# Splitting the turning of the summed deltas: the down layer's half behind the gate product, the up layer's behind the value product

**Profile.** How to read it: one execution, slowest core, us unless ns; L and a number is a source line. 1 busy time by engine, 2 the same in 40 slices (tenths; PEclk the granted TensorE clock), 3 DMA queues, 4 the chain that set the end, 5 groups by cost and what they waited for, 6 DMA issues and landing times.

```text
span 948.3 us, 13789 instructions
## 1 busy us (share of the span) xinstructions
PE 937.0 (99%) x5266; PEld 465.8 (49%) x5266; DVE 675.4 (71%) x1030; ACT 437.5 (46%) x800; POOL 53.3 (6%) x53
## 2 busy tenths in 40 slices
PE   9999989999999999999999999999999999999998
PEld 7555544444444444444444444444444444445486
DVE  5778887767877687767877687857877684256766
ACT  6898676214742166214642166213742255114343
POOL 1000000000000000000000000000000000000564
PEclk9999999999999999999999999999999999999999
DMA  8899543664446443664447543664446534320584
GB/s 286 230 223 218 166 154 98 167 170 147 120 129 177 151 136 98 167 177 144 116 131 182 141 140 101 174 172 145 111 125 181 151 91 140 103 72 29 179 309 178
DMA packets 118810, 145.36 MB, mean 153 GB/s; under 512 B 51796, under 2 KB 57432, under 8 KB 118232
## 3 DMA queue, kind: packets, MB, share of 16 engines
q1 hardware_dynamic: 118744, 144.48, 53.1%
HBM read 112.72 MB, written 20.97 MB: 141 GB/s over the span
## 4 chain that ended last, share of the span: by engine, by line
PE 93%; ACT 3%; DVE 2%; DMA 1%; issue 1%; SPq 0%; DVEq 0%; ACTq 0%
PE bank L1081 22%; PE bank L1082 22%; PE bank L1083 22%; PE bank L1181 10%; PE bank L1140 6%; PE bank L1191 1%; PE bank L1323 1%; PE bank L1314 1%; PE bank L1061 1%; PE bank L1344 1%; PE bank L1346 1%; PE bank L1345 1%; DMA xn<-in_x 1%; PE bank L1353 1%; PE bank L1354 1%
## 5 line engine op out<-in xcount | busy, mean ns | idle before, releaser
L1081 PE MATMUL bank<-x_split,w_hi 128*128 128x512 f16 x1016 | 385.7, 380 | 0.0
L1082 PE MATMUL bank<-x_split,w_hi 128*128 128x512 f16 x1016 | 385.6, 380 | 0.0
L1083 PE MATMUL bank<-x_split,w_lo 128*128 128x512 f16 x1016 | 385.4, 379 | 0.0
L822 DVE STREAM_TRANSPOSE delta_reg<-delta_reg 128x512 f32<-128x512 f32 x256 | 262.5, 1108 | 54.2 <-DMA delta_reg<-in_L_cond_Wdu 20.2
L636 ACT ACTIVATE g<-h 128x512 f32<-128x512 f32 x128 | 80.6, 630 | 309.6 <-DVE h L918 309.6
L1083 PEld LDWEIGHTS bank<-x_split,w_lo 128*128 128x128 f16 x1016 | 99.5, 98 | 120.2 <-issue 0.6
L1081 PEld LDWEIGHTS bank<-x_split,w_hi 128*128 128x128 f16 x1016 | 99.6, 98 | 119.6 <-issue 7.1
L1082 PEld LDWEIGHTS bank<-x_split,w_hi 128*128 128x128 f16 x1016 | 99.5, 98 | 113.5 <-issue 0.5
L918 DVE SCALAR_TENSOR_TENSOR h<-bank,desc,g 128x512 f32<-128x512 f32 x128 | 93.2, 728 | 83.6 <-issue 57.4
L620 ACT ACTIVATE g<-bank,desc 128x512 f32<-128x512 f32 x128 | 87.5, 684 | 115.5 <-PE bank L1083 115.2
L1181 PE MATMUL bank<-wqT,qreg 128*128 128x512 fp8e4 x448 | 101.3, 379 | 0.0
(11 more groups left out here) (175 smaller groups left out, 631.3 us busy)
## 6 DMA issues: line engine op xcount, KB each, us to landing
delta_reg<-in_L_cond_Wdd SPq DMA_DIRECT2D x128, 256.0 KB, 2.9
delta_reg<-in_L_cond_Wdu SPq DMA_DIRECT2D x128, 256.0 KB, 2.9
qreg<-in_L_cond_up_w SPq DMA_DIRECT2D x32, 256.0 KB, 4.7
xr<-in_x SPq DMA_DIRECT2D x30, 256.0 KB, 3.7
x_scratch<-xr SPq DMA_DIRECT2D x30, 256.0 KB, 3.2
xn<-in_x SPq DMA_DIRECT2D x7, 1024.0 KB, 5.9
h<-in_L_cond_down_w SPq DMA_DIRECT2D x4, 1024.0 KB, 7.7
delta_reg<-in_L_cond_down_w SPq DMA_DIRECT2D x8, 512.0 KB, 4.7
```

What stands on the lines that cost most here:

```text
L822: dve.transpose(natT[:, t, k, :, :].rearrange("p a (r e) -> p e a r", e=4), nat[:, v % HALVES, :]).then_inc(nat_turned, 1)
L1081: pe.matmul(bank[:, :], w_hi[:, k, cols], xh[:, par, k, :], start=(k == 0), stop=False)
L1082: pe.matmul(bank[:, :], w_hi[:, k, cols], xl[:, par, k, :], start=False, stop=False)
L1083: mm = pe.matmul(bank[:, :], w_lo[:, k, cols], xh[:, par, k, :], start=False, stop=(k == KD - 1))
```

**Starting point.**

| what | value |
|---|---|
| time, median of 3 runs | 948.66 us (947.7 to 949.74) |
| the profiled execution's own time | 950.06 us |
| its span in the trace | 948.3 us |
| TensorE busy | 937.0 us (99%) |
| VectorE busy | 675.4 us (71%) |
| ScalarE busy | 437.5 us (46%) |
| TensorE's share of the chain that ended last | 93% |
| mean granted clock of TensorE | 0.998 |

**Reference program.**

```python
scale = cond @ norm_w.T + 1.0
h = x * (scale[:, None, :] * jax.lax.rsqrt(ms + EPS))
val, gate = jnp.split(h @ up_w.T, 2, axis=-1)
h = val * jax.nn.gelu(gate, approximate=False)
x = act_quant(h) @ weight_quant(down_w).T + x

dWd = ((h_lang @ Wdd.T + bdd) * 0.1).reshape(B, BN, D)
dWu = ((h_lang @ Wdu.T + bdu) * 0.1).reshape(B, D, BN)
down = jax.nn.relu(jnp.einsum('bld,bnd->bln', x, Wd + dWd) + bd)
up = jnp.einsum('bln,bdn->bld', down, Wu + dWu) + bu
return x + up
```

**Modification.**

`turn_deltas` becomes two functions with the same instructions, waits and semaphore counts. The down layer's half stays between the gate product and the value product; the up layer's half stands behind the value product, ahead of the slot's down product.

```diff
-            def turn_deltas(b):
+            def turn_delta_down(b):
                 if b == 0:
                     pe.wait_ge(delta_back, 16 * NB * (2 + KD))
                     pe.wait_ge(stage_full, GROUPS + 1)
...
                 for k in range(KD):
                     mm = pe.transpose(HY[:, k * P:(k + 1) * P], delta_d[:, b, k * P:(k + 1) * P], identf[:, :])
                 mm.then_inc(delta_turned, 1)
+
+            def turn_delta_up(b):
                 if b > 0:
                     pe.wait_ge(layers_ready, 2 * b)
                 for k in range(KD):
...
                     if last and 10 <= j < 14:
-                        turn_deltas(j - 10)
+                        turn_delta_down(j - 10)
...
                         pe.matmul(TA[:, 0:1], ones[:, :], wtot[:, 0:1], start=True, stop=True).then_inc(ta_full, 1)
+                    if last and 10 <= j < 14:
+                        turn_delta_up(j - 10)
                     if not first and j == 0:
                         spread_scales(c - 1)
```

**Forecast.** The prediction took TensorE, busy 99% of the span, to bound the kernel where the change acts. Two holes of 0.62 us close, 1.24 us: 948.66 - 1.24 = 947.4 us, range 946.3 to 948.9.

**After the run.** Run time stayed within half a per cent, down by 0.18%.

| | before | after |
|---|---|---|
| time, median of 11 runs each | 948.69 us (947.7 to 949.85) | 946.81 us (945.54 to 948.38) |
| ratio of the times | | 0.9982, 95% interval 0.9974 to 0.9990 |
| span of the profiled run | 948.3 us | 943.8 us |
| TensorE busy | 937.0 us | 933.3 us |
| TensorE's share of the chain that ended last | 93% | 95% |

The kernel is 0.18% faster, between 0.10% and 0.26%. The two spans differ by 4.5 us, much more than the medians: the trace before is of an execution of 950.06 us, above all eleven timed, and the trace after is of the fastest of its eleven, 945.54 us. Of the 4.5 us, 3.31 us lie ahead of slot 10, where the two kernels run the same instructions.

The account below looks back on a forecast made before the run.

Parts of the forecast that it names:

- The wait that is taken away: Slots 12 and 13, last chunk: TensorE's wait for VectorE's reading of bank TB goes, 0.62 us each, 1.24 us together.
- The room at the new place: Slot 12: moved transposes come at about 844.18, 2.1 us after TB is free; batch 3's reader isn't held up.
- The value product's earlier start: In the changed slots the value product starts about 0.44 us earlier, which VectorE doesn't need.
- The way to the other side: Four more product-transpose changes each expose a weight load, freed time returns as VectorE waits: about 949.4 us; slower 0.05.
- The gain reaches the end: Behind the changed slots the stages follow TensorE, so the 1.24 us should reach the end nearly whole.
- The size: Whole kernel: a gain of 1.24 us from two closed holes of 0.62 us, 948.66 to 947.4 us.
- the likeliest verdict of the forecast: Whole kernel: no change, within 0.2% (1.9 us), chance 0.78; faster by over 0.2% 0.17, slower 0.05.

**Why the prediction was right.**

**The main cause.** A slot is the work on 128 hidden features: a gate product, a value product and, in slots 9 to 12, a down product. TensorE had stood still in slots 12 and 13 of the last chunk, 0.62 us each time, because it came to a PSUM bank (TB) that VectorE was still reading for the batch before. Moving the up layer's transposes behind the value product let TensorE do 2.6 us of work first, and both holes closed. The stretch from slot 9's down product to the end took 132.2 us before and 131.0 us after: 1.2 us, the two holes.

**The wait that is taken away: right.** It was put at 0.62 us in each of two slots, from the distance of starts: eight transposes had taken 1.50 us where the same eight take 0.88 without a wait. Slot 12 went from 10.13 to 9.51 us, exactly this. The trace's own figure for the wait is 0.41 us, counted from the modelled end of the transposes before (841.15 + 0.60 = 841.75) to 842.16. By the starts the up layer's transposes came at 842.16 instead of 841.15 + 0.44 = 841.59, 0.57 us late, and took 0.49 us instead of 0.44. With the transposes moved only in the two slots that had waited, the stretch was 130.9 us, all of the gain; with them moved only in the two slots that had not, it was 132.15 us, none of it.

**The room at the new place: right.** TensorE was to come 2.1 us after the bank was free. It came 2.08 us after (840.87 against 838.79). VectorE's reading of batch 3 was not held up.

**The value product's earlier start, of which VectorE was said to have no need: of no value, but the reason is wrong.** VectorE's multiplication in slot 12 did wait for the value product, 2.22 us before and 1.15 us after. It comes 1.07 us earlier in its slot, 0.62 and 0.44 us, and nothing is gained by this, because TensorE sets the pace: where only the slots without a hole had the new order, the stretch stayed at 132.15 us.

**Nothing paid for more changes between products and transposes: right.** The way to the other side was that each such change would expose a weight load, with a time of 949.4 us that was given without a working. A slot with the transposes split takes 9.51 us, one with all eight together 9.51 us as well, and the wait for VectorE did not come back.

**The gain reaches the end: right.** This was argued from TensorE being busy for 99% of the span. The run with both halves ahead of the gate product shows it with a dose nearly seven times as large: holes of 8.2 us against none, and a stretch of 139.15 us against 130.9 to 131.0.

**The size: 1.24 us forecast, 1.9 us between the two medians.** The ratio's interval, 0.9974 to 0.9990, means 0.9 to 2.5 us and holds the forecast. It also holds 0.9980, so that the likeliest verdict of the forecast, a change within 0.2%, came out at 0.18% owes something to luck. The prediction did not say that stretches ahead of the change differ from run to run by more than its whole gain. In the two traces they differ by 3.31 us. The first product starts at 16.64 us in one and at 14.87 in the other, 1.77 us. The other 1.55 us lie in the second chunk, where TensorE waits 2.9 us for VectorE in both; these are TensorE's transposes behind that wait and the first products after them, before:

```profile
131.97 1.03 PE L1075 MATMUL bank<-identb,xr 128*128 128x128 bf16 x8 [2.85 <-DVE xr L813]
132.80 0.63 PE L1081 MATMUL bank<-x_split,w_hi 128*128 128x512 f16 x1
133.23 0.63 PE L1082 MATMUL bank<-x_split,w_hi 128*128 128x512 f16 x1
```

and after:

```profile
130.21 0.62 PE L1075 MATMUL bank<-identb,xr 128*128 128x128 bf16 x8 [2.87 <-DVE xr L813]
130.67 0.38 PE L1081 MATMUL bank<-x_split,w_hi 128*128 128x512 f16 x1
130.88 0.38 PE L1082 MATMUL bank<-x_split,w_hi 128*128 128x512 f16 x1
```

The products start 0.43 us apart in the first and 0.21 in the second. The stretches of 2 us around them (busy time and instructions of TensorE, granted clock, share and GB/s of the DMA), before:

```profile
132.00:134.00 2.00, 2.00 (x11) 0.50 0.00 0
134.00:136.00 2.00, 2.00 (x8) 0.71 0.09 22
```

and after:

```profile
132.00:134.00 2.00, 2.00 (x11) 1.00 0.08 4
134.00:136.00 2.00, 2.00 (x11) 1.00 0.77 219
```

The granted clock had fallen to 0.50, the level of 1.2 GHz, behind that wait, and was back at 2.4 GHz some 3 us later; in the other trace it didn't fall. Of the runs timed beside the four experiments, 21 of 27 of the kernel before have a mean granted clock below 1.000, and 5 of 11 of the changed kernel. All of this lies 680 us ahead of the changed code.

The six traces together speak against a tie to the edit. The first product starts between 14.87 and 16.64 us in them. From there to slot 9's down product it is 797.9 to 798.5 us in the four whose clock did not fall behind the wait, 799.45 us before, and 800.58 us with both halves behind the value product, the other trace whose clock fell (why it took 1.1 us more than the kernel before is open). That kernel has the gain as well, and its slot 9 still comes as late as before (816.00 against 816.09).

With the transposes moved only where they had waited the time was 1.5 us below the kernel before, and with both halves behind the value product 1.1 us below; with the change itself 1.9. The three kernels have the same stretch (130.9 to 131.0 us), so the change is worth 1.2 us, and I take the other 0.6 us of its median for the spread ahead of it. That last step is an inference. The clock alone doesn't account for it: among runs with a mean granted clock of 1.000 the medians are 948.03 us before (6 runs) and 946.17 after (6), 1.9 us apart, and among those below it 948.80 (21) and 947.27 (5), 1.5 us apart. All runs of the three kernels without a hole have a median of 947.2 us (32 runs), those of the two kernels with both holes 948.66 (38 runs): 1.5 us, with a 95% interval, by resampling the runs, of about 1.0 to 2.0 that holds the 1.2. Why the changed kernel's own runs came out lower still, and why its clock fell less often, is not settled.

The Trainium skill, page "TensorE: Matmul & The Clock Gate", section "What's actually happening", says of the slow matmuls at a kernel's start that their number is "run-variable" for one and the same kernel. The traces agree in kind: the same eight early transposes took 1.92 us in the trace before, 1.04 us in the one after, and between these in the other four. That this is the clock isn't shown, as the granted clock is recorded as 1.00 there in both.

The Trainium skill, page "Perfetto Trace Analysis", section "Optimization Strategy", says that a gap which repeats on the engine that should be saturated can mean too little SBUF or PSUM for the next tile. The trace agrees: the gap of 0.62 us came twice, in the two slots where the bank was still being read. Here a later place for the writer removed it; another bank was not tried.

**What to carry to other kernels.**

When an engine that bounds the kernel waits for a buffer to be read, look for independent work in its own stream that can go ahead of the wait: 2.6 us of products in front of the transposes hid all of a hole of 0.62 us, twice. Price the hole by the distance of starts against a slot without the wait, not by the wait that the trace counts (0.62 against 0.41 us). Where the gain is smaller than the spread of whole runs, compare the traces from a common instruction just ahead of the change to the end: that measure agreed within 0.1 us between kernels whose medians differed by 0.8 us.

**What the runs showed of the hardware.**

Going from products to four or eight transposes and back cost nothing beyond the transposes: slots took 9.51 us with the eight together or split four and four, and 8.63 us in the chunk before the last of the kernel before (down products at 719.77 and 728.40), where the slot has no transposes. The difference, 0.88 us, is eight times the 0.11 us at which they start behind each other. Behind the wait for VectorE in the second chunk the granted clock fell in two of the six traces, where TensorE had been idle for 2.85 and 2.75 us, and not in the other four, where the idle lasted 2.82, 2.87, 2.88 and 2.95 us. So its length doesn't tell these cases apart. In the trace before the fall cost 1.55 us.
